# A factored recommendation model on one core: another order for the last tile, and the mirror of the outer weights added in another place of the first step

## The chip, the core and the metric

The kernel runs on one core of one Trainium2 chip. The metric is the device time of one execution in microseconds (us). Five engines matter: TensorE (PE; its weight loads are PEld), VectorE (DVE), ScalarE (ACT), GpSimd (POOL) and SyncE (SP, which issues most of the transfers). Each runs its own list of instructions in order; semaphores join them.

## The reference

For 2048 samples, 32 embedding rows of 64 numbers are looked up in 32 tables of 6250 rows. Three products with learned weights give 256 features, and a small network follows:

```python
emb = tables[jnp.arange(F)[None, :], sparse]          # B x 32 x 64
Lz = jnp.einsum('bfe,dfe->bd', emb, Wz) + bz
inner = jnp.einsum('bie,bje->bij', emb, emb)
Lp_inner = jnp.einsum('bij,dij->bd', inner, Wpi) + bpi
s = emb.sum(axis=1)
outer = s[:, :, None] * s[:, None, :]
Lp_outer = jnp.einsum('bij,dij->bd', outer, Wpo) + bpo
L1 = Lz + Lp_inner + Lp_outer + B1
deep_x = jnp.concatenate([L1, dense], axis=1)
h = jnp.tanh(deep_x @ W1 + b1)
h = jnp.tanh(h @ W2 + b2)
out = (h @ W3 + b3)[:, 0]
```

All of it is in 32-bit floats, apart from one split table .

## The kernel before

**Tiles and steps.** The samples are cut into 16 tiles of 128. POOL gathers 30 of the 32 fields of each tile with one indirect transfer per field (`emb<-tables`, L238), 480 in all, in four quarters of a tile (8, 8, 8 and 6 fields). The other two ("hot") fields are fetched on PE: `spread_quotients` (L311) sends row numbers across the partitions, `mark_hot` (L538, DVE) makes one-hot masks, `fetch_exact` (L318, float table `hot_raw`, tiles 0 and 1) or `fetch_hot` (L326, table split in three bfloat16 parts, tiles 2 to 15) multiplies them by the table, and `pick_hot` (L547, L551, DVE) takes the row. The splitting of the table is shared by ACT (L691, L697, L702) and DVE (L486, L492) during tile 0.

**A tile's work.** Each quarter is transposed on PE (`transposes`, L253, into the bank `ps_t`), copied by DVE (`quarter_in`, L559, to `linT`), and spread by ACT (`spread_quarter`, L685, to `xg`). DVE sums the fields (`quarter_sum`, `sum_quarters`, giving `s_half`), and PE completes the sum s (`sum_halves`, L260, in `s_bank`). `grams` g = 0 to 3 (L275) make the inner products in `ps_g`; half of each is moved out by DVE (`gram_lo`) and half by ACT (`gram_hi`), both on L439. `contract_linear` (L282), `contract_inner` (L290) and `contract_outer` (L297) add the three products with the weights in one bank.

**The outer product.** ACT copies s to `s_twice` (L727), SP stores it to `s_scratch` in DRAM and reads it back rotated, two transfers of together 1.06 MB, into `rot_pairs` (L223). DVE multiplies that by s (`form_pairs`, L579 and L581). As s_i s_j is symmetric, only half of the rotations are made, and the weights come in two arrays, `wpo_a` and its mirror `wpo_b`, whose sum is what `contract_outer` needs. ACT copies the mirror to a PSUM bank in 8 pieces (`mirror_to_psum`, L715) and DVE adds each to `wpo_sb` (`add_mirror`, L505), once, in the first step.

**Order.** `step(t)` is written out by hand for each engine: tile t is transposed, tile b = t - 1 is contracted, and tile x = t - 2 goes through `contract_outer`, `turn_l1` (a transposition, L305), `bias_l1` (DVE, L591) and the three layers (L333 and L336, L343, L349; their activations on ACT are L732, L737, L741). The order on PE in the last step and behind it is:

```python
                if last:
                    transposes(t, parity, use, 2)
                    contract_outer(b)
                    turn_l1(b)
                    contract_linear(t, parity, 0, KQ)
...
                transposes(t, parity, use, 3)
```

Of the kernel before, what the change touches and what calls it, by code (L numbers as in the profile page):

```python
# [13 lines left out]
P = 128  # L14
# [5 lines left out]
def build_rec(nc, sparse_t, dense_t, tables, wz_t, wpi_t, wpo_a, wpo_b, w1, w2, w3,  # L20
# [29 lines left out]
    with ExitStack() as ctx:  # L50
# [6 lines left out]
        def sem(name):  # L57
# [48 lines left out]
        wpo_mirror = hot_raw[:].rearrange("p n a c -> p (n a c)")[:, 0:NR * D1].rearrange("p (c n) -> p c n", n=D1)  # L106
        exact_one_hot = xg[:, 1].rearrange("p b f -> p (b f)")[:, 0:NH * C1 * TB].rearrange(
            "p (n a b) -> p n a b", n=NH, a=C1)
# [9 lines left out]
        HOT_PS = [ps_hot[:, (n + 1) * 512:(n + 1) * 512 + HC] for n in range(NH)]  # L118
        ps_l1 = pb("ps_l1", [P, 4, TB])
# [5 lines left out]
        ps_sum = [ps_mlp, s_bank]  # L125
# [3 lines left out]
        PIECES = NH * C1  # L129
        ps_y = ps_mlp[0:1, DH + 1, :]  # L130
# [20 lines left out]
        mirror_loaded = sem("mirror_loaded")  # L151
# [20 lines left out]
        rot_loaded = sem("rot_loaded")  # L172
        pairs_ready = sem("pairs_ready")
# [20 lines left out]
        def _(sp):  # L194
# [12 lines left out]
            sp.dma_start(wpo_sb[:], wpo_a).then_inc(wpo_loaded, DMA_INC)  # L207
            sp.dma_start(w1_sb[:], w1[0:D1, :].rearrange("(c p) n -> p c n", p=P)).then_inc(mlp_loaded, DMA_INC)
# [6 lines left out]
            with sp.Fori(0, NT) as t:  # L215
                sp.wait_ge(s_ready, t + 1)
                sp.dma_start(s_dram, s_twice[:]).then_inc(s_stored, DMA_INC)
                sp.wait_ge(s_stored, (t + 1) * DMA_INC)
                for h in range(2):
                    chunks = NR - h  # L220
                    src = bass.AP(tensor=s_dram.tensor, offset=h * TB,
                                  ap=[[TB, E], [2 * TB, chunks], [1, TB]])
                    sp.dma_start(s_rot[h * E:(h + 1) * E, 0:chunks, :], src).then_inc(rot_loaded, DMA_INC)  # L223
            sp.wait_ge(y_ready, 1 + NT)
# [19 lines left out]
        def _(pe):  # L244
# [48 lines left out]
            def contract_outer(t):  # L293
                pe.wait_ge(pairs_ready, t + 1)
                for c in range(NR):
                    k = P if c < NR - 1 else E
# [4 lines left out]
            def turn_l1(t):  # L301
                pe.wait_ge(l1_copied, t + 1)
                pe.wait_ge(y_ready, t + 1)
                for d in range(DH):
                    mm = nc.tensor.transpose(ps_mlp[:, d, :], l1_rows[:, d * P:(d + 1) * P], id_sb[:])  # L305
                mm.then_inc(l1_turned, 1)

            def spread_quotients(t):
                pe.wait_ge(quot_ready, t + 1)
                for n in range(NH):  # L310
                    mm = nc.tensor.matmul(ps_g[:, 0, n, :], quot_now[:, n:n + 1].to_broadcast([P, P]),  # L311
# [3 lines left out]
            def fetch_exact(t, n):  # L315
                pe.wait_ge(one_hot_ready, t * NH + n + 1)
                for a in range(C1):
                    mm = nc.tensor.matmul(HOT_PS[n], exact_one_hot[:, n, a, :], hot_raw[:, n, a, :],  # L318
# [3 lines left out]
            def fetch_hot(t, n):  # L322
# [5 lines left out]
                mm.then_inc(hot_fetched, 1)  # L328

# [21 lines left out]
            def step(t, parity, use, first=False, last=False):  # L351
# [13 lines left out]
                contract_linear(b, before, 6, 10)  # L365
                transposes(t, parity, use, 0)
# [11 lines left out]
                if last:  # L378
                    transposes(t, parity, use, 2)
                    contract_outer(b)  # L380
                    turn_l1(b)
                    contract_linear(t, parity, 0, KQ)
# [7 lines left out]
            spread_quotients(0)  # L390
            pe.wait_ge(hot_loaded, NH * DMA_INC)
# [4 lines left out]
            spread_quotients(1)  # L396
# [9 lines left out]
            pe.wait_ge(wpo_summed, SUM_STEPS)  # L406
# [5 lines left out]
            t, parity = NT - 1, 1  # L412
            layer1(t - 1)
# [14 lines left out]
            layer1(t)  # L428
# [19 lines left out]
        def _(dve):  # L448
# [51 lines left out]
            def add_mirror(lo, hi):  # L500
                for i in range(lo, hi):
                    dve.wait_ge(wpo_loaded, DMA_INC)
# [31 lines left out]
            def mark_hot(t):  # L534
                dve.wait_ge(quot_spread, t + 1)
                for n in range(NH):
                    marks = exact_one_hot if isinstance(t, int) and t < 2 else one_hot
                    nc.vector.tensor_tensor(marks[:, n], ps_g[:, 0, n, :].unsqueeze(1).to_broadcast([P, C1, TB]),  # L538
# [3 lines left out]
            def pick_hot(t, parity, n):  # L542
# [4 lines left out]
                nc.vector.tensor_tensor(picked[:, n], HOT_PS[n].rearrange("p (c e) -> p c e", e=E),  # L547
# [35 lines left out]

            def copy_l1(t):
# [3 lines left out]
            def bias_l1(t):  # L588
                dve.wait_ge(l1_turned, t + 1)
                for d in range(DH):  # L590
# [3 lines left out]
            def step(t, parity, first=False, last=False):  # L594
# [9 lines left out]
                gram_lo(b, 1)  # L604
                gram_lo(b, 2)
                gram_lo(b, 3)
# [9 lines left out]
                if first:  # L616
                    add_mirror(2, 6)
                if last:
                    quarter_in(t, parity, 2)
                    copy_l1(b)  # L620
                    quarter_sum(t, parity, 2)
                    bias_l1(b)
                else:
# [3 lines left out]
                    if first:  # L627
                        add_mirror(6, SUM_STEPS)
                    quarter_sum(t, parity, 2)
                quarter_in(t, parity, 3)  # L630
                quarter_sum(t, parity, 3)
# [3 lines left out]
            mark_hot(0)  # L635
            take_high(0)
            take_high(1)
            split_pieces(2, 4)
            next_quotients(1)
# [6 lines left out]
            mark_hot(1)  # L646
# [23 lines left out]
            form_pairs(NT - 1)  # L670
# [4 lines left out]
        def _(act):  # L675
# [33 lines left out]
            def mirror_to_psum(lo, hi):  # L709
                act.wait_ge(mirror_loaded, DMA_INC)  # L710
                act.wait_ge(pairs_ready, 1)
# [16 lines left out]

            def tanh1(t):
# [14 lines left out]
            def step(t, parity, first=False):  # L744
# [9 lines left out]
                if not first:  # L754
                    tanh1(x)
# [113 lines left out]
```

## Time and profile before

| | us |
|---|---|
| median of 3 runs | 653.0 (652.93 to 656.34) |
| the profiled execution | 653.59 |
| its span | 651.8 |
| PE busy | 603.2 (93%) |
| POOL busy | 453.8 (70%) |
| DVE busy | 390.9 (60%) |
| ACT busy | 350.9 (54%) |

The span runs from the first to the last instruction. PE is busy in nearly all of it, except in the first tile and step and behind the last step. POOL's transfers have 0.30 us between them that count as idle, so its list of gathers is nearly as long as the kernel although its busy share is 70%. The clock that TensorE was granted is 0.973 of the full one on the mean.

### The profile page before, as it was taken

How to read it: one execution, taken by the hardware profiler on the slowest of the kernel's cores; microseconds unless marked ns; L12 is line 12 of the kernel's file. 1: busy time of each engine (PE TensorE's matmuls, PEld its weight loads, DVE VectorE, ACT ScalarE, POOL GpSimd, SP SyncE). 2: the span in 40 equal slices, each digit the busy share in tenths (PEclk: the TensorE clock that was granted, in tenths of full speed). 3: DMA queues.
4: the chain of work that ended last, by engine and by line, in shares of the span. 5: the costliest groups of instructions: out<-in, count | busy, mean ns of one | idle time of the engine just before them, and what ended most of it. 6: DMA issues, size and time to landing. Idle time of an engine off the chain costs nothing.

```text
span 651.8 us, 10541 instructions
## 1 busy us (share of the span) xinstructions
PE 603.2 (93%) x3684; PEld 459.7 (71%) x3684; DVE 390.9 (60%) x904; ACT 350.9 (54%) x888; POOL 453.8 (70%) x484
## 2 busy tenths in 40 slices
PE   0974768999999999999999999999999999999987
PEld 0434636868786877878786877778787878778765
DVE  4577374847565665848475665748476665647260
ACT  0676443736464555737464645637464645637450
POOL 6777777777777777777777777777777777777000
PEclk9986978999999999999999999999999999999988
DMA  8934933736363553636363554636373644636040
GB/s 264 367 29 41 221 27 30 94 27 98 27 94 29 69 55 42 81 26 97 26 97 27 64 58 41 82 27 96 26 97 26 80 44 45 79 31 95 4 72 1
DMA packets 54618, 46.23 MB, mean 71 GB/s; under 512 B 9379, under 2 KB 46131, under 8 KB 53811
## 3 DMA queue, kind: packets, MB, share of 16 engines
q0 software_dynamic: 15360, 15.76, 28.9%
q1 hardware_dynamic: 39092, 27.98, 20.2%
q10 hardware_dynamic: 144, 2.23, 1.0%
q8 instruction: 11, 0.18, 0.1%
q14 instruction: 11, 0.09, 0.0%
HBM read 44.87 MB, written 1.06 MB: 70 GB/s over the span
## 4 chain that ended last, share of the span: by engine, by line
PE 88%; DMA 5%; DVE 4%; ACT 2%; issue 1%; SPq 1%; DVEq 0%; ACTq 0%
PE ps_l L297 19%; PE ps_g L326 17%; PE ps_l L282 17%; PE ps_g L275 10%; PE ps_l L290 8%; PE ps_t L253 4%; PE ps_mlp L336 3%; DMA rot_pairs<-s_scratch 3%; PE ps_g L318 2%; PE ps_mlp L333 2%; DMA hot_raw<-hot_t 2%; PE s_bank L260 2%; PE ps_mlp L343 1%; ACT xg L685 1%; PE ps_mlp L305 1%
## 5 line engine op out<-in xcount | busy, mean ns | idle before, releaser
L238 POOL DMA_INDIRECT emb<-tables,base_and_raw x480 | 453.6, 945 | 149.1 <-issue 144.7
L685 ACT COPY xg<-linT 64x256 f32<-64x256 f32 x256 | 162.6, 635 | 141.2 <-DVE linT L559 138.3
L439 DVE COPY gram<-ps_g 32x64 f32<-32x64 f32 x512 | 136.8, 267 | 43.9 <-PE ps_g L275 37.4
L439 ACT COPY gram<-ps_g 32x64 f32<-32x64 f32 x512 | 137.8, 269 | 32.9 <-PE ps_g L275 27.2
L297 PE MATMUL ps_l<-wpo_sb,rot_pairs 128*128 128x256 f32 (+1 forms) x544 | 125.0, 386 | 2.6 <-DVE wpo_sb L505 2.6
L326 PE MATMUL ps_g<-hot_tab,one_hot 128*128 128x448 bf16 x588 | 117.8, 357 | 9.5 <-DVE one_hot L538 9.5
L282 PE MATMUL ps_l<-wz_sb,linT 128*128 128x256 f32 x512 | 124.5, 386 | 0.0
L297 PEld LDWEIGHTS ps_l<-wpo_sb,rot_pairs 128*128 128x128 f32 (+1 forms) x544 | 102.0, 192 | 21.1 <-issue 8.2
L282 PEld LDWEIGHTS ps_l<-wz_sb,linT 128*128 128x128 f32 x512 | 92.5, 191 | 15.3 <-issue 3.4
L326 PEld LDWEIGHTS ps_g<-hot_tab,one_hot 128*128 128x128 bf16 x588 | 58.0, 99 | 62.0 <-DVE one_hot L538 9.9
L563 DVE TENSOR_REDUCE s_part<-xg 128x64 f32<-128x512 f32 x64 | 43.6, 681 | 54.8 <-ACT xg L685 54.8
L275 PE MATMUL ps_g<-xg 64*128 64x128 f32 x1024 | 71.5, 286 | 0.0
L275 PEld LDWEIGHTS ps_g<-xg 64*128 64x128 f32 x1024 | 62.4, 192 | 8.6 <-issue 5.5
L547 DVE TENSOR_TENSOR picked<-ps_g,rest_mask 128x448 f32<-128x448 f32 x32 | 19.9, 623 | 72.6 <-PE ps_g L326 72.6
L290 PE MATMUL ps_l<-wpi_sb,gram 128*128 128x256 f32 x256 | 59.7, 387 | 2.4 <-DVE gram L439 2.4
L290 PEld LDWEIGHTS ps_l<-wpi_sb,gram 128*128 128x128 f32 x256 | 48.6, 195 | 8.9 <-DVE gram L439 2.6
L559 DVE COPY linT<-ps_t 128x512 f32<-128x512 f32 x64 | 43.9, 686 | 14.1 <-PE ps_t L253 12.8
L579 DVE TENSOR_TENSOR rot_pairs<-rot_pairs,s_bank 128x2048 f32<-128x2048 f32 x16 | 36.5, 2282 | 12.6 <-DMA rot_pairs<-s_scratch 12.5
L253 PE MATMUL ps_t<-id_sb,emb 128*128 128x128 f32 x256 | 38.4, 273 | 0.0
L253 PEld LDWEIGHTS ps_t<-id_sb,emb 128*128 128x128 f32 x256 | 32.0, 141 | 8.8 <-issue 1.5
L318 PE MATMUL ps_g<-hot_raw,xg 128*128 128x448 f32 x56 | 26.4, 631 | 11.7 <-DMA hot_raw<-hot_t 6.8
L727 ACT COPY s_twice<-s_bank 128x128 f32<-128x128 f32 x16 | 4.3, 266 | 50.2 <-PE s_bank L260 50.2
(66 smaller groups left out, 325.6 us busy)
## 6 DMA issues: line engine op xcount, KB each, us to landing
rot_pairs<-s_scratch SPq DMA_DIRECT2D x16, 544.0 KB
rot_pairs<-s_scratch SPq DMA_DIRECT2D x16, 512.0 KB
emb<-tables,base_and_raw POOLq DMA_INDIRECT x480, 3.3
hot_raw<-hot_t SPq DMA_DIRECT2D x2, 1568.0 KB, 10.4
wpo_sb<-wpo_a SPq DMA_DIRECT2D x1, 2176.0 KB, 25.3
hot_raw<-wpo_b ACTq DMA_DIRECT2D x1, 2176.0 KB, 12.9
wz_sb<-wz_t SPq DMA_DIRECT2D x1, 2048.0 KB, 17.4
wpi_sb<-wpi_t SPq DMA_DIRECT2D x1, 1024.0 KB, 20.0
```

Of the source, the lines that this page charges most:

```text
L238: nc.gpsimd.indirect_dma_start(out=emb[:, parity, c, :], out_offset=None, in_=rows, in_offset=bass.IndirectOffsetOnAxis(ap=row_of[:, t * F ...
L253: mm = nc.tensor.transpose(ps_t[:, k, :], emb[:, parity, c:c + 2, :].rearrange("p c e -> p (c e)"), id_sb[:])
L275: mm = nc.tensor.matmul(ps_g[:, g % 2, h * GQ + i, :], x, x, start=True, stop=True)
L282: nc.tensor.matmul(l1_out, linT[:, parity, k, :], wz_sb[:, k, :], start=(k == 0), stop=False)
L290: mm = nc.tensor.matmul(l1_out, gram[:, j, :], wpi_sb[:, j, :], start=False, stop=False)
L297: mm = nc.tensor.matmul(l1_out, pairs[0:k, c, :], wpo_sb[0:k, c, :], start=False, stop=(c == NR - 1))
L318: mm = nc.tensor.matmul(HOT_PS[n], exact_one_hot[:, n, a, :], hot_raw[:, n, a, :], start=(a == 0), stop=(a == C1 - 1))
L326: mm = nc.tensor.matmul(HOT_PS[n], one_hot[:, n, a, :], hot_tab[:, n, part, a, :], start=(a == 0 and part == 0), stop=(a == C1 - 1 and par ...
L439: last = copy(dst, src)
L559: nc.vector.tensor_copy(linT[:, parity, ks, :], ps_t[:]).then_inc(lin_ready, 1)
L563: nc.vector.reduce_sum(s_part[:, j, :], xg[:, parity, :, j * CQ:(j + 1) * CQ], AX_X).then_inc(part_ready, 1)
L685: last = nc.scalar.copy(xg[g * E:(g + 1) * E, parity, :, f0:f0 + KQ], src.rearrange("p k b -> p b k"))
```

## The change

Of the start: the mirror `wpo_b` was loaded by ACT in the middle of the first step into the room of `hot_raw`. Now SP loads it among the weights, into the room of `rot_pairs`. Its 8 pieces are copied and added between the gram moves of the first step (ACT and DVE), through `ps_mlp` and `ps_t` in place of `ps_mlp` and `s_bank`. The rotated sums of tile 0 can be loaded only when the mirror has been used, so SP waits for the eighth addition, and so does PE before it transposes into `ps_t`. `form_pairs` of tile 0 stands behind the second `quarter_in`. The masks of the hot rows of tile 1 get rooms of their own (`linT`, and other slots of `ps_g`) and are made at once behind those of tile 0.

Of the end: in the last step, quarter 3 is transposed ahead of `turn_l1`. Behind it `sum_halves` stands directly behind gram 0, grams 2 and 3 come sooner among the linear products, the rotated sums of the last tile are loaded and multiplied in three parts (chunks 0 to 6, 6 to 12, 12 to 17), the dense part of layer one is computed ahead of `contract_inner` in the bank `ps_t`, and of the last `bias_l1` one half is done by ACT (from `s_bank`) beside DVE.

```diff
-        exact_one_hot = xg[:, 1].rearrange("p b f -> p (b f)")[:, 0:NH * C1 * TB].rearrange(
-            "p (n a b) -> p n a b", n=NH, a=C1)
+        wpo_mirror = rot_pairs[:].rearrange("p a c n -> p (a c n)").rearrange("p (c n) -> p c n", n=D1)
+        EXACT = 2
...
-        ps_sum = [ps_mlp, s_bank]
+        ps_sum = [ps_mlp, ps_t]
...
+        ROUNDS = [(0, 6), (6, 12), (12, NR)]
+        ps_last = ps_t
...
             sp.dma_start(wpo_sb[:], wpo_a).then_inc(wpo_loaded, DMA_INC)
+            sp.dma_start(wpo_mirror, wpo_b).then_inc(wpo_loaded, DMA_INC)
...
+            def rotate_sums(t):
                 sp.wait_ge(s_ready, t + 1)
                 sp.dma_start(s_dram, s_twice[:]).then_inc(s_stored, DMA_INC)
                 sp.wait_ge(s_stored, (t + 1) * DMA_INC)
+                if isinstance(t, int) and t == 0:
+                    sp.wait_ge(wpo_summed, SUM_STEPS)
...
+            for r, (lo, hi) in enumerate(ROUNDS):
+                for h in range(2):
+                    chunks = min(hi, NR - h) - lo
...
+            def last_dense():
+                for m in range(DH):
+                    nc.tensor.matmul(ps_last[:, m, :], w1_dense[:, m * P:(m + 1) * P], dense_sb[:, (NT - 1) * TB:],
+                                     start=(m == 0), stop=False)
+
+            def last_layer1():
+                pe.wait_ge(l1_ready, NT)
+                for k in range(DH):
+                    if k == 1:
+                        pe.wait_ge(upper_l1_ready, 1)
+                    for m in range(DH):
+                        mm = nc.tensor.matmul(ps_last[:, m, :], w1_sb[:, k, m * P:(m + 1) * P], l1[:, k, :],
+                                              start=False, stop=(k == DH - 1 and m == DH - 1))
+                mm.then_inc(layer1_done, 1)
...
                 contract_linear(b, before, 6, 10)
+                if first:
+                    pe.wait_ge(wpo_summed, SUM_STEPS)
                 transposes(t, parity, use, 0)
...
             grams(t, parity, 0)
+            sum_halves(t)
             grams(t, parity, 1)
-            sum_halves(t)
             layer2(t - 1)
-            contract_linear(t, parity, 2 * KQ, 3 * KQ)
+            contract_linear(t, parity, 2 * KQ, 10)
+            grams(t, parity, 2)
             layer3(t - 1)
-            grams(t, parity, 2)
-            contract_linear(t, parity, 3 * KQ, FH)
+            contract_linear(t, parity, 10, 13)
             grams(t, parity, 3)
+            contract_linear(t, parity, 13, FH)
+            last_dense()
...
+                for g in range(1, NQ):
+                    if first:
+                        add_mirror(2 * g - 2, 2 * g)
+                    gram_lo(b, g)
+                if first:
+                    add_mirror(2 * NQ - 2, SUM_STEPS)
                 quarter_in(t, parity, 0)
-                form_pairs(b)
+                if not first:
+                    form_pairs(b)
+                quarter_in(t, parity, 1)
                 if first:
-                    add_mirror(0, 2)
-                quarter_in(t, parity, 1)
+                    form_pairs(b)
...
+            def bias_upper_l1():
+                act.wait_ge(l1_turned, NT)
+                nc.scalar.activation(l1[:, 1, :], s_bank[:, 1, :], ACT.Identity,
+                                     bias=l1_bias[:, 1:2]).then_inc(upper_l1_ready, 1)
```

The first place is DVE's list in the first step. The names are `gram` (the moves of the grams), `wpo_sb` (the addition of a piece of the mirror, from `ps_mlp`, `s_bank` or `ps_t`), `linT` (`quarter_in`), `rot_pairs` (`form_pairs`) and `one_hot` (`mark_hot` for tile 2). Before:

```order
L439 COPY gram<-ps_g 32x2x4x8 x32
L559 COPY linT<-ps_t 128x512
L579 TENSOR_TENSOR rot_pairs<-rot_pairs,s_bank 128x2048
L581 TENSOR_TENSOR rot_pairs<-rot_pairs,s_bank 64x128
L505 TENSOR_TENSOR wpo_sb<-wpo_sb,ps_mlp 128x512
L505 TENSOR_TENSOR wpo_sb<-wpo_sb,s_bank 128x512
L559 COPY linT<-ps_t 128x512
L538 TENSOR_TENSOR one_hot<-ps_g,quot_sb 128x896 x2
```

and in the changed kernel:

```order
L555 TENSOR_TENSOR wpo_sb<-wpo_sb,ps_mlp 128x512
L555 TENSOR_TENSOR wpo_sb<-wpo_sb,ps_t 128x512
L489 COPY gram<-ps_g 32x2x4x8 x8
L555 TENSOR_TENSOR wpo_sb<-wpo_sb,ps_mlp 128x512
L555 TENSOR_TENSOR wpo_sb<-wpo_sb,ps_t 128x512
L612 COPY linT<-ps_t 128x512 x2
L632 TENSOR_TENSOR rot_pairs<-rot_pairs,s_bank 128x2048
L634 TENSOR_TENSOR rot_pairs<-rot_pairs,s_bank 64x128
L590 TENSOR_TENSOR one_hot<-ps_g,quot_sb 128x896 x2
```

All eight additions (the last four are shown) now stand between and behind the gram moves, ahead of `form_pairs`; before, six of them stood behind it.

The second place is PE's list behind the last step's `contract_outer` (L297 before, L324 now). The names are `ps_t<-id_sb,emb` (`transposes`), `ps_mlp<-id_sb,l_rows` (`turn_l1`), `ps_l<-wz_sb` (`contract_linear`), `ps_g<-xg` (`grams`), `s_bank` (`sum_halves`) and `ps_l<-wpi_sb` (`contract_inner`). Before, from the grams on:

```order
L275 MATMUL ps_g<-xg 128x128 x16
L260 MATMUL s_bank<-s_half,stack_sb 128x64 x2
L343 MATMUL ps_mlp<-h,w_sb 128x128 x2
L282 MATMUL ps_l<-wz_sb,linT 128x256 x4
L349 MATMUL ps_mlp<-h,w_sb 1x128
L275 MATMUL ps_g<-xg 128x128 x8
L282 MATMUL ps_l<-wz_sb,linT 128x256 x4
L275 MATMUL ps_g<-xg 128x128 x8
L290 MATMUL ps_l<-wpi_sb,gram 128x256 x8
```

and in the changed kernel:

```order
L297 MATMUL ps_g<-xg 128x128 x8
L282 MATMUL s_bank<-s_half,stack_sb 128x64 x2
L297 MATMUL ps_g<-xg 128x128 x8
L390 MATMUL ps_mlp<-h,w_sb 128x128 x2
L304 MATMUL ps_l<-wz_sb,linT 128x256 x2
L297 MATMUL ps_g<-xg 128x128 x8
L396 MATMUL ps_mlp<-h,w_sb 1x128
L304 MATMUL ps_l<-wz_sb,linT 128x256 x3
L297 MATMUL ps_g<-xg 128x128 x8
L304 MATMUL ps_l<-wz_sb,linT 128x256 x3
L364 MATMUL ps_t<-dense_y,w_dense 128x128 x2
L312 MATMUL ps_l<-wpi_sb,gram 128x256 x8
```

The sums now stand behind the first gram instead of the second, gram 2 stands two linear products sooner and gram 3 one sooner, and three linear products and the two dense products stand between the last gram and `contract_inner`.

The third place is SP's list around the rotated sums of tile 0. In the changed kernel, with what each waits for:

```order
L224 DMA s_scratch<-s_twice 128x128 [waits s_ready]
L232 DMA rot_pairs<-s_scratch 64x17x128 [waits wpo_summed,s_stored]
L232 DMA rot_pairs<-s_scratch 64x16x128
L235 UNCONDITIONAL_BRANCH
L235 ISA
```

The same two transfers waited before for `s_stored` alone.

## Rows read from the trace of the kernel before

**Rows 1.** The page, its first line.

```profile
span 651.8 us, 10541 instructions
```

**Rows 2.** Chain that ended last, 50 to 112 us: start us, us, what.

```profile
63.52 17.41 DMA rot_pairs<-s_scratch
80.95 2.29 DVE rot_pairs L579
...
86.10 1.01 DVE one_hot L538
87.15 6.13 PE ps_g L326 x21
...
100.74 9.48 PE ps_l L297 x34
```

**Rows 3.** The page's transfers: out<-in, queue, count, KB, us to landing.

```profile
hot_raw<-wpo_b ACTq DMA_DIRECT2D x1, 2176.0 KB, 12.9
```

**Rows 4.** Timeline of SP: start us, us, the transfers' issue.

```profile
113.78 1.30 SPq L223 DMA_DIRECT2D rot_pairs<-s_scratch  x2
...
623.57 1.34 SPq L223 DMA_DIRECT2D rot_pairs<-s_scratch  x2
```

**Rows 5.** Timeline of DVE: start us, us, what, [idle before <-releaser].

```profile
44.43 0.69 DVE L559 COPY linT<-ps_t 128x512 f32<-128x512 f32 x1 [0.23 <-PE ps_t L253]
...
61.54 4.55 DVE L439 COPY gram<-ps_g 32x64 f32<-32x64 f32 x16 [3.22 <-PE ps_g L275]
...
84.81 0.68 DVE L505 TENSOR_TENSOR wpo_sb<-wpo_sb,s_bank 128x512 f32<-128x512 f32 x1
...
123.87 2.29 DVE L579 TENSOR_TENSOR rot_pairs<-rot_pairs,s_bank 128x2048 f32<-128x2048 f32 x1 [0.67 <-DMA rot_pairs<-s_scratch]
...
631.53 2.29 DVE L579 TENSOR_TENSOR rot_pairs<-rot_pairs,s_bank 128x2048 f32<-128x2048 f32 x1 [1.71 <-DMA rot_pairs<-s_scratch]
```

**Rows 6.** Timeline of ACT in the first step.

```profile
84.04 0.58 ACT L715 COPY s_bank<-hot_raw 128x512 f32<-128x512 f32 x1
```

**Rows 7.** Timeline of PE in the first step.

```profile
58.40 1.09 PE L260 MATMUL s_bank<-s_half,stack_sb 128*128 128x64 f32 x4 [8.30 <-DVE s_half L570]
...
97.53 0.60 PE L253 MATMUL ps_t<-id_sb,emb 128*128 128x128 f32 x4
```

**Rows 8.** Stretches: us, length, PE busy (x), granted clock, DMA share, GB/s.

```profile
102.00:103.00 1.00, 1.00 (x4) 0.50 0.37 25
...
631.00:631.50 0.50, 0.50 (x3) 0.50 0.00 0
...
648.00:648.50 0.50, 0.50 (x3) 0.50 0.00 0
```

**Rows 9.** Timeline of PE behind the last transposes of quarter 2.

```profile
603.23 0.60 PE L253 MATMUL ps_t<-id_sb,emb 128*128 128x128 f32 x4
...
611.88 0.44 PE L305 MATMUL ps_mlp<-id_sb,l_rows 128*128 128x128 f32 x2 [0.52 <-DVE l_rows L586]
...
629.96 5.38 PE L290 MATMUL ps_l<-wpi_sb,gram 128*128 128x256 f32 x16 [2.41 <-DVE gram L439]
635.17 7.70 PE L297 MATMUL ps_l<-wpo_sb,rot_pairs 128*128 128x256 f32 x34
...
644.52 0.48 PE L333 MATMUL ps_mlp<-dense_y,w_dense 16*128 16x128 f32 x2 [0.70 <-DVE l L591]
...
647.42 1.11 PE L343 MATMUL ps_mlp<-h,w_sb 128*128 128x128 f32 x4 [0.72 <-ACT h L732]
```

**Rows 10.** Timeline of ACT behind the last step.

```profile
619.46 2.24 ACT L439 COPY gram<-ps_g 32x64 f32<-32x64 f32 x8 [1.00 <-PE ps_g L275]
...
627.59 2.22 ACT L439 COPY gram<-ps_g 32x64 f32<-32x64 f32 x8 [0.51 <-PE ps_g L275]
```

**Rows 11.** The last gather on POOL, and the page's row of all gathers.

```profile
602.21 0.94 POOL L238 DMA_INDIRECT emb<-tables,base_and_raw  x1 [0.30 <-issue]
...
emb<-tables,base_and_raw POOLq DMA_INDIRECT x480, 3.3
```

More of the change, by code:

```diff
@@ L172, in build_rec @@
         rot_loaded = sem("rot_loaded")
+        round_loaded = [sem(f"round_loaded{r}") for r in range(len(ROUNDS))]
+        upper_l1_ready = sem("upper_l1_ready")
         pairs_ready = sem("pairs_ready")
@@ L293, in contract_outer @@
             def contract_outer(t):
-                pe.wait_ge(pairs_ready, t + 1)
+                last = isinstance(t, int) and t == NT - 1
+                if not last:
+                    pe.wait_ge(pairs_ready, t + 1)
                 for c in range(NR):
+                    for r, (lo, _) in enumerate(ROUNDS):
+                        if last and c == lo:
+                            pe.wait_ge(pairs_ready, t + 1 + r)
                     k = P if c < NR - 1 else E
@@ L412, in _ @@
             t, parity = NT - 1, 1
+            turn_l1(t - 1)
+            contract_linear(t, parity, 0, KQ)
             layer1(t - 1)
@@ L582, in form_pairs, with form_last_pairs @@
                                         ALU.mult).then_inc(pairs_ready, 1)
+            def form_last_pairs():
+                for r, (lo, hi) in enumerate(ROUNDS):
+                    dve.wait_ge(round_loaded[r], 2 * DMA_INC)
+                    whole = min(hi, NR - 1)
+                    mm = nc.vector.tensor_tensor(pairs[:, lo:whole, :], s_rot[:, lo:whole, :],
+                                                 ps_s.unsqueeze(1).to_broadcast([P, whole - lo, TB]), ALU.mult)
+                    if hi == NR:
+                        mm = nc.vector.tensor_tensor(pairs[0:E, NR - 1, :], s_rot[0:E, NR - 1, :], ps_s[0:E, :],
+                                                     ALU.mult)
+                    mm.then_inc(pairs_ready, 1)
             def copy_l1(t):
@@ L589, in bias_l1 @@
                 dve.wait_ge(l1_turned, t + 1)
-                for d in range(DH):
+                for d in range(1 if isinstance(t, int) and t == NT - 1 else DH):
                     last = nc.vector.tensor_scalar(l1[:, d, :], ps_mlp[:, d, :], l1_bias[:, d:d + 1], None, ALU.add)
@@ L626, in step @@
                     pick_hot(t + 1, 1 - parity, 1)
-                    if first:
-                        add_mirror(6, SUM_STEPS)
                     quarter_sum(t, parity, 2)
                 quarter_in(t, parity, 3)
+                if last:
+                    bias_l1(b)
                 quarter_sum(t, parity, 3)
@@ L635, in _ @@
             mark_hot(0)
+            next_quotients(1)
+            mark_hot(1)
             take_high(0)
@@ L669, in _ @@
                 gram_lo(NT - 1, g)
-            form_pairs(NT - 1)
+            form_last_pairs()
             copy_l1(NT - 1)
@@ L747, in step @@
                 gram_hi(b, 0)
-                if first:
-                    act.wait_ge(hot_split, PIECES)
-                    act.wait_ge(hot_fetched, 2 * NH)
-                    act.dma_start(wpo_mirror, wpo_b).then_inc(mirror_loaded, DMA_INC)
-                gram_hi(b, 1)
-                gram_hi(b, 2)
-                if not first:
-                    tanh1(x)
-                gram_hi(b, 3)
+                for g in range(1, NQ):
+                    if first:
+                        mirror_to_psum(2 * g - 2, 2 * g)
+                    if not first and g == NQ - 1:
+                        tanh1(x)
+                    gram_hi(b, g)
+                if first:
+                    mirror_to_psum(2 * NQ - 2, SUM_STEPS)
                 if not first:
```

78 lines of the change are left out of this document (40 added, 38 removed).

## The prediction

> **What bounds the kernel now.** I read the chain of work that ended last first. From about 110 us to the end it is PE, step after step without a wait, and these steps are the same list before and after the change, so I cost them at nothing. What is left is the first step, where the chain leaves PE, and the stretch behind the last step. The span is 651.8 us [rows 1] and the profiled execution took 653.59, so 1.8 lie outside the span; it stands 0.6 above the median of 653.0. I count differences in the trace and take them from the median.
>
> In the first step the chain runs: rotated sums of tile 0 in flight for 17.41 us until 80.93, `form_pairs`, additions, `mark_hot`, `fetch_hot` of tile 2 from 87.15, a pause before 100.74, and `contract_outer` of tile 0, which takes 9.48 and ends at 110.22 [rows 2]. The same work takes 7.70 at the end of the kernel [rows 9]. The difference of 1.78 is the clock: the granted one is 0.50 at 102, so 1.2 GHz instead of 2.4 [rows 8]. Ahead of it PE had stood still from 98.13 (its last transposes, 97.53 plus 0.60 [rows 7]) to 100.74, which is 2.6 us, for the last addition to `wpo_sb`.
>
> At the end, PE waits 0.52 for `l_rows` before `turn_l1`, 2.41 for the last moved gram before `contract_inner`, and 0.70 and 0.72 between the layers [rows 9].
>
> A second list is nearly as long as PE's: POOL's gathers follow each other without a wait, the last begins at 602.21 and a gather lands 3.3 after it begins [rows 11], so at 605.5. Quarter 2 of the last tile is complete six gathers of 1.25 (0.94 and a pause of 0.30) earlier, at 598.0, and PE transposes it at 603.23 [rows 9]. So PE may become at most 5.2 us earlier before this list stops it.
>
> **The first step, part by part.**
>
> The masks of tile 1 move into a time when DVE waits for the table, so they cost nothing; without that cover the two masks would cost 1.0 each [rows 2]. What they free is small: DVE is then busy with ACT's pieces of the table, not with PE. The one wait that goes is 0.23 at 44.43, for transposes that now come sooner [rows 5]. With the handoff I take 0.3, so `sum_halves` of tile 0 begins at 58.1 instead of 58.40 [rows 7].
>
> The mirror. The gram moves begin at 61.54 [rows 5], now at 61.24. DVE's list is four groups of moves of 2.28 (half of 4.55 for two [rows 5]) and eight additions of 0.60 (0.68 each, begun every 0.60): 9.1 + 4.8 = 13.9. Each pair of additions needs copies by ACT, 0.58 each [rows 6], which ACT makes while DVE moves or adds; only in the first group does DVE wait for one whole copy with its handoff, 0.7, and later ones cost 0.1 to 0.2 each, 0.4 together. So the last addition ends at 61.24 + 13.9 + 0.7 + 0.4 = 76.2. PE waits for it before it transposes quarter 0 of tile 1. That wait of some 5 us costs nothing by itself: behind it PE has about 8 us of work, and is done near 84, still ahead of `mark_hot`. What does stand behind it is SP: the rotated sums can only be asked for at 76.3.
>
> The rotation. In tile 0 it took 17.41 [rows 2], beside the 2.2 MB of the mirror, which took 12.9 [rows 3]. That transfer is gone from here (it now rides with the weights, long before it is needed). In the second tile, beside gathers alone, from issue to `form_pairs` it took 123.87 - 113.78 = 10.1; in the last one, without gathers, 631.53 - 623.57 = 8.0 [rows 4, 5]. Gathers run in the first step, so I take 10.1: `form_pairs` begins at 86.4 instead of 80.95. It takes 2.5 with its short second part; then comes `mark_hot` at once, with 1.05 to PE's start (86.10 to 87.15 [rows 2]). So `fetch_hot` of tile 2 begins at 86.4 + 2.5 + 1.05 = 89.95, which is 2.8 later than before. This is the step that speaks against the change.
>
> What comes back: from this start to the end of the transposes of quarter 3 it took 98.13 - 87.15 = 10.98, so they end at 100.9. No addition is left to wait for; the pause of 2.6 is gone, and with it the slow clock. `contract_outer` takes 7.70 and ends at 108.6, against 110.22. The first step gains **1.6**.
>
> **The end, part by part.**
>
> Quarter 3 is transposed while DVE copies `l_rows`, so the wait of 0.52 [rows 9] is filled and gram 0 is ready 0.5 sooner. ACT bounds what follows: from 619.46 it moves four halves of grams with a copy of the sums and two small activations between them, until 627.59 + 2.22 = 629.81, with one wait of 0.51 for the last gram [rows 10]. Gram 3 now comes sooner on PE than ACT is free, so this wait goes as well. `contract_inner` begins 0.5 + 0.5 = **1.0** sooner, at about 628.95.
>
> The gap before it: PE is now busy with its list until about 627.55 - 0.5 + 0.9 (the two dense products, 0.48 each) = 627.9 or a little less, so the gap falls from 2.41 to 1.1 to 1.3. Does it still bring the slow clock, whose price is 1.78? A gap of 2.41 did (0.50 at 631) and so did the gaps of 0.70 and 0.72 with little work between them (0.50 at 648) [rows 8, 9]. I take the slow clock as the likelier, three to two. The Trainium skill (TensorE: Matmul & The Clock Gate, Part 1) has the clock fall only after a real stretch of idleness, which this gap is not: by it the 1.78 comes back, and the result is the first rival below. The fall at 648, behind two short gaps, speaks against it.
>
> The loads in three parts: the sums are ready about 0.5 sooner, and six issues of about 0.67 replace two. Before, the pairs were complete at 634.0 (631.53 plus 2.5), 1.2 ahead of `contract_outer` at 635.17 [rows 5, 9]. In three parts only the first is needed at its start, so it stays off the path: nothing.
>
> The layers: of four plus two products before `tanh1` the two dense ones are gone, 0.42 each from start to start: 0.8. Halving DVE's `bias_l1` saves 0.3 of the 0.70 that PE waits [rows 9], as ACT does the other half in time for the third product. Together **1.1**.
>
> Sum: 1.6 + 1.0 + 1.1 = 3.7, and 653.0 - 3.7 = **649.3 us** (0.57% faster). For this case alone 648.5 to 650.5, as handoffs were estimated in each term.
>
> **The rivals.**
>
> First, the clock stays at 2.4 GHz before `contract_inner`: 1.8 more, **647.5**. 25 in 100.
>
> Second, the rotation of tile 0 lands as fast as the last one, in 8.0: `fetch_hot` begins at 87.9 and the first step gains 3.7: **647.2**. Against it: gathers run. 7 in 100.
>
> Third, the change doesn't do what it says at the start: the alternation of ACT and DVE costs 1.5 to 2 more than I counted (each of the eight handoffs 0.2 more), the last addition comes at 78, and the first step gains nothing; or a slow clock follows anyway. Only the end is left: **651** to 652. 20 in 100.
>
> Fourth, the other side: what made the rotation of tile 0 slow was not the mirror's transfer. Then it takes 17.4 again, `fetch_hot` begins 7.3 later than I say, the first step loses 5.7, and the result is 653.0 + 5.7 - 2.1 = **656.6**. It decides from 17 us on (10.1 + 3.7 + 3.2). For it: the second tile's 10.1 was measured in another place. Against it: 3.2 MB moved in that stretch before and 1.06 now. 6 in 100.
>
> The gathers as a new bound (5.2 us of room, 1.6 used, at most 3.7) are excluded in all these cases.
>
> **How the numbers follow.** The forecast has 42 in 100. The three faster cases and the slower ones leave 8 in 10 between 646.9 and 652.2. Measurements of this kernel tell about 0.5% from no change, which is 3.3 us, at 649.7. Faster by more than that: 32 of the 42, and the first two rivals, 64. Within it: 10 of the 42 and the third, 30. Slower: 6.
>
> **What would show it.** In the profile after: the last addition to `wpo_sb` at 76.2; `form_pairs` of tile 0 at 86.4; `fetch_hot` at 90.0, no wait before the first `contract_outer`, which takes 7.7 and ends at 108.6; the steps behind it as long as before; `contract_inner` after a gap of 1.1 to 1.3, 5.4 long if the clock fell and 3.6 (5.38 - 1.78) if not; the layers from `l_rows` to the end 1.1 shorter. Wrong would make it: a rotation longer than 12, a pause of PE over 2 us elsewhere, or gathers that land later because the mirror is loaded beside the first ones.

## The result and the profile after

The changed kernel takes **646.16 us** (median of 4, 644.85 to 647.49) against 652.96 for the kernel before: 0.9886 of it, 95% interval 0.9858 to 0.9915. In a second set of runs it was 645.44 against 653.15, 0.9872 (0.9844 to 0.9900). The forecast was 649.3, with a range from 646.9: the kernel gained 6.8, almost twice the 3.7 that the sum had given. The profiled execution of the changed kernel took 644.85, its span is 643.0, 8.8 below that of [rows 1]; it is the fastest of its four, so the parts below add up to 8.8 and not to 6.8.

The page of the changed kernel, its first line and the clock granted in 40 slices (each digit is a slice, in tenths of full speed):

```profile
span 643.0 us, 10544 instructions
...
PEclk9985899999999999999999999999999999999999
```

The chain that ended last, in the first step (start us, us, what), which answers to [rows 2]:

```profile
74.43 1.29 DVE wpo_sb L555 x2
75.81 0.66 SPq L232
76.51 9.40 DMA rot_pairs<-s_scratch
85.98 2.16 issue
88.14 0.27 DVE rot_pairs L634
88.41 1.01 DVE one_hot L590
89.47 4.15 PE ps_g L358 x21
93.62 0.44 PE ps_t L275 x4
94.05 3.97 PE ps_g L358 x21
98.03 0.44 PE ps_t L275 x4
98.46 7.54 PE ps_l L324 x34
106.00 0.59 PE s_bank L282 x4
```

The rotated sums are asked for at 75.81 and in use at 85.98; `fetch_hot` of tile 2 begins at 89.47, 2.3 later than before, takes 4.15 instead of 6.13, and nothing is waited for before `contract_outer`, which ends at 106.00 instead of 110.22. (In the kernel before, all eight additions stood behind `form_pairs`, not six of them; the last one is what its `contract_outer` waited 2.61 for.) The timeline of PE shows what lies ahead of it:

```profile
75.77 1.12 PE L275 MATMUL ps_t<-id_sb,emb 128*128 128x128 f32 x4 [5.04 <-DVE wpo_sb L555]
76.68 4.92 PE L304 MATMUL ps_l<-wz_sb,linT 128*128 128x256 f32 x12
...
82.32 3.62 PE L312 MATMUL ps_l<-wpi_sb,gram 128*128 128x256 f32 x16
89.47 4.15 PE L358 MATMUL ps_g<-hot_tab,one_hot 128*128 128x448 bf16 x21 [3.53 <-DVE one_hot L590]
```

PE stands still 5.04 for the last addition, and behind that pause it pays for the slow clock too: the granted clock is 0.50 from 75 to 81 us, and the twelve records of linear products take 4.92, where they took 2.76 in the kernel before. It has time there, since the masks for `fetch_hot` come later still. The slow stretch uses up a part of that time: PE is done at 85.94 and stands still only 3.53 ahead of `fetch_hot`, where it had stood 9.5. Behind the last step, which answers to [rows 9]:

```profile
599.01 0.60 PE L275 MATMUL ps_t<-id_sb,emb 128*128 128x128 f32 x4
...
607.07 0.66 PE L275 MATMUL ps_t<-id_sb,emb 128*128 128x128 f32 x4
607.66 0.44 PE L333 MATMUL ps_mlp<-id_sb,l_rows 128*128 128x128 f32 x2
...
624.80 3.69 PE L312 MATMUL ps_l<-wpi_sb,gram 128*128 128x256 f32 x16 [0.75 <-ACT gram L489]
628.33 7.70 PE L324 MATMUL ps_l<-wpo_sb,rot_pairs 128*128 128x256 f32 x34
...
637.43 1.16 PE L373 MATMUL ps_t<-l,w_sb 128*128 128x128 f32 x8 [0.45 <-DVE l L655]
639.30 0.71 PE L390 MATMUL ps_mlp<-h,w_sb 128*128 128x128 f32 x4 [0.72 <-ACT h L804]
```

`contract_inner` follows a gap of 0.75 and takes 3.69 instead of 5.38. The stretches there (us, length, PE busy, granted clock, DMA share, GB/s) show that the clock stayed at 2.4 GHz through the gap, in `contract_inner` and in the second layer, where in both it had been 1.2 [rows 8]:

```profile
624.00:624.50 0.50, 0.06 (x1) 1.00 1.24 210
...
625.00:625.50 0.50, 0.50 (x3) 1.00 0.81 143
...
639.50:640.00 0.50, 0.50 (x4) 1.00 0.00 0
```

The difference of the two spans by place:

| stretch | before | after | gained | forecast |
|---|---|---|---|---|
| start to the end of the first `contract_outer` | 110.22 | 106.00 | 4.2 | 1.6 |
| from there to the last quarter 2 | 493.01 | 493.01 | 0 | 0 |
| quarter 2 to `contract_inner` | 26.73 | 25.79 | 0.9 | 1.0 |
| `contract_inner` to `contract_outer` | 5.21 | 3.53 | 1.7 | 0 |
| `contract_outer` to the end | 16.63 | 14.67 | 2.0 | 1.1 |

### The profile page after: what moved, and what is told of

Same layout as the page of the kernel before. It is cut to its first block, busy times and chain, and to the rows that moved or that the text cites. A ratio compares the mean times of both kernels' runs of the same rounds, so it can differ in the third digit from the quotient of the medians.

```text
span 643.0 us, 10544 instructions
## 1 busy us (share of the span) xinstructions
PE 601.3 (94%) x3684; PEld 458.7 (71%) x3684; DVE 390.6 (61%) x905; ACT 350.5 (55%) x889; POOL 453.4 (71%) x484
## 4 chain that ended last, share of the span: by engine, by line
PE 86%; ACT 4%; DVE 4%; DMA 3%; issue 2%; SPq 1%; DVEq 0%
PE ps_l L324 19%; PE ps_g L358 17%; PE ps_l L304 16%; PE ps_g L297 10%; PE ps_l L312 8%; PE ps_t L275 4%; PE ps_mlp L383 3%; DMA hot_raw<-hot_t 2%; PE ps_mlp L380 2%; ACT gram L489 2%; ACT xg L750 2%; DMA rot_pairs<-s_scratch 1%; PE s_bank L282 1%; PE ps_g L350 1%; PE ps_mlp L390 1%
## 5 line engine op out<-in xcount | busy, mean ns | idle before, releaser
L304 PE MATMUL ps_l<-wz_sb,linT 128*128 128x256 f32 x512 | 127.0, 392 | 0.0
L324 PE MATMUL ps_l<-wpo_sb,rot_pairs 128*128 128x256 f32 (+1 forms) x544 | 123.2, 382 | 0.0
L358 PE MATMUL ps_g<-hot_tab,one_hot 128*128 128x448 bf16 x588 | 115.8, 352 | 3.5 <-DVE one_hot L590 3.5
L324 PEld LDWEIGHTS ps_l<-wpo_sb,rot_pairs 128*128 128x128 f32 (+1 forms) x544 | 100.8, 190 | 17.8 <-issue 5.3
L304 PEld LDWEIGHTS ps_l<-wz_sb,linT 128*128 128x128 f32 x512 | 94.2, 194 | 16.2 <-issue 3.6
L297 PE MATMUL ps_g<-xg 64*128 64x128 f32 x1024 | 72.1, 286 | 0.2 <-DVE gram L489 0.2
L297 PEld LDWEIGHTS ps_g<-xg 64*128 64x128 f32 x1024 | 62.6, 192 | 9.2 <-issue 6.0
L312 PE MATMUL ps_l<-wpi_sb,gram 128*128 128x256 f32 x256 | 58.0, 379 | 0.7 <-ACT gram L489 0.7
L632 DVE TENSOR_TENSOR rot_pairs<-rot_pairs,s_bank 128x2048 f32<-128x2048 f32 x15 | 34.2, 2281 | 5.1 <-DMA rot_pairs<-s_scratch 5.1
L604 DVE TENSOR_REDUCE emb<-picked 128x64 f32<-128x448 f32 x32 | 29.7, 927 | 1.1
```

The lines of the kernel that those rows point to most:

```text
L297: mm = nc.tensor.matmul(ps_g[:, g % 2, h * GQ + i, :], x, x, start=True, stop=True)
L304: nc.tensor.matmul(l1_out, linT[:, parity, k, :], wz_sb[:, k, :], start=(k == 0), stop=False)
L312: mm = nc.tensor.matmul(l1_out, gram[:, j, :], wpi_sb[:, j, :], start=False, stop=False)
L324: mm = nc.tensor.matmul(l1_out, pairs[0:k, c, :], wpo_sb[0:k, c, :], start=False, stop=(c == NR - 1))
L358: mm = nc.tensor.matmul(HOT_PS[n], one_hot[:, n, a, :], hot_tab[:, n, part, a, :], start=(a == 0 and part == 0), stop=(a == C1 - 1 and par ...
L632: nc.vector.tensor_tensor(pairs[:, 0:NR - 1, :], s_rot[:, 0:NR - 1, :], ps_s.unsqueeze(1).to_broadcast([P, NR - 1, TB]), ALU.mult)
```

## The experiments

Each was timed beside the kernel before; "medians" are of all its executions. Of single executions of one kernel some differ by 3 us and more, so the cause is read from the profiles and the medians say how much of it stays.

**The two halves apart.** `start_only` is the changed kernel with the end of the kernel before, `end_only` the other way round.

> The start of the change alone; the end is that of the kernel before (as one part of the rotated sums, old order, old layers). Theory A (the excess over the forecast is the clock): the first step gains 4.2 us, of which 2.0 because fetch_hot of tile 2 runs at 2.4 GHz (about 4.1 us instead of 6.1) and 1.8 in contract_outer; about 648.8. Rival B (fetch_hot ran faster by chance of the profiled execution only): the gain varies from run to run between 2.2 and 4.2, so 649 to 651.

> The end of the change alone; the start is that of the kernel before. Theory A: the end gains 4.5 us where the clock stays at 2.4 GHz through contract_inner and the layers, 2.1 where it doesn't; runs between 648.5 and 651. Rival B (the end's gain hangs on what the start does): less than 2.

Measured: `start_only` 650.34 against 653.73, 0.9944 (0.9919 to 0.9968); `end_only` 648.46, 0.9916 (0.9884 to 0.9948). The halves gain 3.4 and 5.3, together 8.7, within their intervals the 7 to 8 of the whole: neither needs the other. The median of `start_only` is not theory A's 648.8; it lies among rival B's 649 to 651. That of `end_only` is at the lower end of theory A's range. From the timelines of PE of `start_only`:

```profile
88.62 4.15 PE L358 MATMUL ps_g<-hot_tab,one_hot 128*128 128x448 bf16 x21 [3.11 <-DVE one_hot L588]
...
625.23 5.38 PE L312 MATMUL ps_l<-wpi_sb,gram 128*128 128x256 f32 x16 [2.42 <-DVE gram L487]
```

and of `end_only`:

```profile
85.41 5.98 PE L356 MATMUL ps_g<-hot_tab,one_hot 128*128 128x448 bf16 x21 [9.45 <-DVE one_hot L587]
...
627.22 3.69 PE L310 MATMUL ps_l<-wpi_sb,gram 128*128 128x256 f32 x16 [0.83 <-ACT gram L486]
```

Each slow place goes with the half that shortens its gap, and stays with the other. In the profile of `start_only` the layers at the end ran slow as well (18.1 from the start of `contract_outer` to the end, against 16.6 [rows 1, 9]), which took back 1.4 of what the start had gained.

**The gaps filled, nothing else changed.** Extra products whose results nobody uses keep PE at work in the kernel before.

```diff
+            def fill(room, count):
+                for _ in range(count):
+                    nc.tensor.matmul(room, id_sb[:], wz_sb[:, 0, :], start=True, stop=True)
...
+                    if first:
+                        fill(ps_hot[:, 3 * 512:3 * 512 + D1], 21)
                     fetch_hot(t + 1, 0)
...
+            fill(ps_hot[:, 0:D1], 6)
             pe.wait_ge(wpo_summed, SUM_STEPS)
```

(that is `fill_first`; `fill_last` has five of them into `ps_t` ahead of the last `grams_moved`).

> The kernel before, with 21 extra products (9.1 us) into the free fourth bank of ps_g ahead of fetch_hot of tile 2 and 6 (2.6 us) ahead of the first contract_outer, results unused. Theory A: fetch_hot of tile 2 takes 4.1 instead of 6.1 and contract_outer 7.7 instead of 9.5, together 3.9 less, so about 649. Rival C: both stay as long as they were, 653.

> The kernel before, with 5 products into the free bank ps_t (2.2 us of extra work on PE, results unused) in the gap ahead of the last contract_inner; no step moves. Theory A: contract_inner takes 3.6 instead of 5.4 and the kernel gains 1.7 (651.3) though it has more work. Rival C (contract_inner was slow for another reason, such as operands just written by DVE and ACT): no gain, 653.

Measured: `fill_first` 650.61 against 653.73, 0.9951 (0.9928 to 0.9975), with 12 us more work on PE and no step moved. Its timeline:

```profile
86.52 4.13 PE L326 MATMUL ps_g<-hot_tab,one_hot 128*128 128x448 bf16 x21
...
98.24 7.79 PE L297 MATMUL ps_l<-wpo_sb,rot_pairs 128*128 128x256 f32 x34
```

The same instructions on the same data take 4.13 and 7.79 instead of 6.13 and 9.48. Rival C is gone. By the medians the gain is 3.1, of the 3.9 forecast. `fill_last` was 653.46, 0.9982 (0.9955 to 1.0009), no difference that can be told, though its `contract_inner` is as fast as forecast:

```profile
629.07 3.69 PE L290 MATMUL ps_l<-wpi_sb,gram 128*128 128x256 f32 x16
633.12 7.80 PE L297 MATMUL ps_l<-wpo_sb,rot_pairs 128*128 128x256 f32 x34 [0.36 <-DVE rot_pairs L586]
...
646.26 1.23 PE L343 MATMUL ps_mlp<-h,w_sb 128*128 128x128 f32 x4 [0.71 <-ACT h L737]
```

The 1.7 came (3.69 for 5.38) and part of it went again: `contract_outer` now waits 0.36 for the pairs, which the slow clock had hidden, so that from the start of `contract_inner` to that of `contract_outer` 1.2 is left (4.05 for 5.21). In this execution the layers ran slow from the middle of the first one on, where before only those behind `tanh1` had, which took another 1.0; `before_again` below had the same without any filling. The forecast of 1.7 for the whole kernel was a miss by the median, which fell by 0.3; the interval, from 2.9 faster to 0.6 slower, excludes neither 1.2 nor nothing.

**The gap made longer again.** `gap_back` puts the last three linear products and the dense ones behind `contract_inner`.

```diff
-            contract_linear(t, parity, 13, FH)
-            last_dense()
             grams_moved(t)
             contract_inner(t)
+            contract_linear(t, parity, 13, FH)
+            last_dense()
```

> The changed kernel with its last three linear products and the two dense products of the last tile put behind contract_inner instead of ahead of it, so the gap ahead of contract_inner grows from 0.75 to 2.9 us. The moved work is 2.2 us on the path that ends last. Theory A: the slow clock comes back as well, 1.7 more, so 3.9 slower than the changed kernel (650). Rival D (the clock has nothing to do with the gap): 2.2 slower (648.3), contract_inner stays 3.7 long.

Measured: 648.79 against 645.44 for the changed kernel beside it, 3.4 slower, and from its timeline:

```profile
623.55 6.72 PE L312 MATMUL ps_l<-wpi_sb,gram 128*128 128x256 f32 x16 [2.85 <-ACT gram L489]
```

The gap of 2.85 brings the slow clock back; it costs 3.0 in this execution, where nearly the whole of `contract_inner` is slow, more than the 1.7 before. The median, 3.4 slower, lies between theory A's 3.9 and rival D's 2.2. Over its ten executions the mean granted clock ran from 0.970 to 0.983, against 0.978 to 0.984 for the changed kernel, so the slow clock may be missing in some of them; only the profiled one (0.973) can be looked into.

**One part of the end undone at a time**, from the changed kernel:

> The changed kernel with its last layers as before: dense products behind l1, both halves of bias_l1 on DVE, all in ps_mlp. By the prediction 1.1 us slower than the changed kernel; the gap ahead of contract_inner grows to about 1.4, and if that brings the slow clock back (theory A allows it), up to 1.8 more.

> The changed kernel with the rotated sums of the last tile loaded and multiplied in one part. The prediction had the three parts at nothing. By it: no difference. Rival G (with contract_inner at 3.5, the pairs come last): the sums land 8.0 after 619.0, pairs are ready at 629.5, contract_outer waits 1.2 for them.

> The changed kernel with grams, sums and linear products of the last tile in the old order (quarter 3 still ahead of turn_l1). By the prediction 0.5 slower for ACT's wait for gram 3; the gap ahead of contract_inner is 1.3 longer, about 2.0, so theory A expects the slow clock in part of the executions, up to 1.7 more.

> The changed kernel with quarter 3 of the last tile transposed behind turn_l1 and four linear products, as before. By the prediction 0.5 slower.

Their medians were 646.66, 647.35, 647.22 and 645.66 (the kernel before: 653.44; ratios 0.9895, 0.9899, 0.9911 and 0.9884, with intervals of some 0.002 to either side), against 645.4 to 646.2 for the changed kernel in other sets: too close to rank by time. From the timelines of PE, one row of `tail_back`, `one_part` and `grams_back` each:

```profile
627.26 3.69 PE L312 MATMUL ps_l<-wpi_sb,gram 128*128 128x256 f32 x16 [1.38 <-ACT gram L488]
```

```profile
630.70 7.80 PE L324 MATMUL ps_l<-wpo_sb,rot_pairs 128*128 128x256 f32 x34 [1.44 <-DVE rot_pairs L644]
```

```profile
625.22 3.69 PE L312 MATMUL ps_l<-wpi_sb,gram 128*128 128x256 f32 x16 [1.82 <-DVE gram L488]
```

Gaps of 1.38 and 1.82 left the clock at 2.4 GHz: what theory A allowed there did not come. What each part is worth can be read from the stretches of the table above. `tail_back` has the old layers at 2.4 GHz and takes 16.01 from the start of `contract_outer` to the end, against 14.67: the new layers save 1.3 in work and waits. `grams_back` takes 26.33 from quarter 2 to `contract_inner`, and `q3_back`, where the old wait of 0.52 ahead of `turn_l1` is back, 26.26, against 25.79: 0.5 each, as expected. With one part, `contract_outer` waits 1.44 for the pairs, as rival G had it, and begins 5.12 behind `contract_inner` instead of 3.53: the three parts are worth 1.6 once `contract_inner` is fast.

**The changed kernel again.**

> The changed kernel itself, in more rounds: the clock is the only thing that I know to vary between its executions. Theory A: median 645 to 647, spread 3 us or so, with contract_inner at 3.7 in most of them.

Measured: 643.44 to 647.32, median 645.44. In its profile `contract_inner` took 3.69, but `fetch_hot` was slower than in the first:

```profile
88.80 5.78 PE L358 MATMUL ps_g<-hot_tab,one_hot 128*128 128x448 bf16 x21 [4.79 <-DVE one_hot L590]
```

So the gap ahead of `fetch_hot`, 3.0 to 5.1 us in eight profiles of kernels with this start, brings the slow clock in some executions and not in others: 4.15 behind gaps of 3.0 to 3.5 (five profiles), 5.6 to 5.8 behind 4.7 to 5.1 (three). The rotation makes most of the difference between the gaps: from its issue to `form_pairs` it took 9.4 to 10.1 in the five and 10.8 to 11.2 in the three. That is rival B in part: how fast `fetch_hot` runs does vary between executions, and it goes with the length of the gap.

**That gap filled.** `after_fill` has 8 extra products there.

> The changed kernel with 8 extra products (3.5 us, results unused) into the free fourth bank of ps_g ahead of fetch_hot of tile 2, where PE waits 3.5 to 4.8 us. In one profile of the changed kernel fetch_hot took 4.15 us, in another 5.78. Theory A: with the gap filled it takes 4.15 in every execution, the median falls by 0 to 1 (644.9) and the slow end of the spread goes. Rival H (the spread comes from elsewhere): nothing changes.

Measured: 645.04 (643.3 to 646.04), 0.9872 (0.9850 to 0.9893). `fetch_hot` took 4.14, in the one execution that was profiled. The ratio to the kernel before is the same as without the filling (0.9872), so no gain can be told. The upper end of the spread came down from 647.3 to 646.0; with six executions each this is not enough to say that the spread is the clock's alone. Its trace shows something else:

```profile
606.48 0.66 PE L275 MATMUL ps_t<-id_sb,emb 128*128 128x128 f32 x4 [0.23 <-DMA emb<-tables,base_and_raw]
```

The last gather began at 603.13 in this execution, 1.15 later than in the first profile of the changed kernel (601.98), and PE waited for it: with the start 1.0 shorter (105.0 for 106.0) the gathers were the bound here already.

**The kernel before again**, one execution.

> The kernel before once more, for a second trace. Theory A: the three slow places (fetch_hot of tile 2, the first contract_outer, the last contract_inner) are slow again, since their gaps are the same, and the layers at the end are slow in a part of the executions.

It took 655.45. From its timeline:

```profile
86.94 6.77 PE L326 MATMUL ps_g<-hot_tab,one_hot 128*128 128x448 bf16 x21 [8.77 <-DVE one_hot L538]
...
101.17 9.48 PE L297 MATMUL ps_l<-wpo_sb,rot_pairs 128*128 128x256 f32 x34 [2.61 <-DVE wpo_sb L505]
```

```profile
630.37 5.38 PE L290 MATMUL ps_l<-wpi_sb,gram 128*128 128x256 f32 x16 [2.39 <-DVE gram L439]
...
645.38 1.22 PE L336 MATMUL ps_mlp<-l,w_sb 128*128 128x128 f32 x4
```

All three slow places are there, and its first layer is slow from the second product on, where in the other trace the slow clock came only behind `tanh1`.

**What bounds it next.** `early_rot` lets SP load the rotated sums of tile 0 after the fifth addition, since the room of `s_rot` overlaps only the first five pieces of the mirror:

```diff
-                    sp.wait_ge(wpo_summed, SUM_STEPS)
+                    sp.wait_ge(wpo_summed, 5)
```

> The changed kernel with SP waiting for the fifth addition instead of the eighth before it loads the rotated sums of tile 0 (their room overlaps only the first five pieces of the mirror). Theory E (the gathers are the next bound): the first step gains about 3 us, contract_outer of tile 0 ends near 103, but PE then waits for the gather of the last tile's quarter 2, and the kernel gains only 1 (645.2). Rival F (gathers have more room than their landing of 3.3 us says): all 3, 643.

Measured: **643.08** (643.02 to 643.60), 0.9844 (0.9818 to 0.9869), the best of all, 2.4 below the changed kernel beside it, with the narrowest spread. The number is rival F's, not theory E's 645.2. From its timeline of PE:

```profile
85.51 4.15 PE L358 MATMUL ps_g<-hot_tab,one_hot 128*128 128x448 bf16 x21 [0.27 <-DVE one_hot L590]
...
94.34 7.70 PE L324 MATMUL ps_l<-wpo_sb,rot_pairs 128*128 128x256 f32 x34
```

```profile
597.00 0.66 PE L275 MATMUL ps_t<-id_sb,emb 128*128 128x128 f32 x4 [1.15 <-DMA emb<-tables,base_and_raw]
...
605.39 0.66 PE L275 MATMUL ps_t<-id_sb,emb 128*128 128x128 f32 x4 [0.20 <-DMA emb<-tables,base_and_raw]
```

The first step gained 4.0 more (102.0 for 106.0), but PE now waits for the gathers of quarters 2 and 3, the last of which lands 3.3 after 602.05, at 605.4. So the mechanism of theory E holds, and its size was wrong: quarter 2 was ready for PE at 597.00, 1.0 sooner than the prediction's 598.0, and the room ahead of the gathers was 6.2 (603.23 to 597.00) instead of 5.2. What the start gains beyond this point is lost in front of the last gathers.

`early_q2` and `early_q2_copy` transpose quarter 2 of the last tile behind `contract_outer`:

> As early_rot, and in the last step quarter 2 is transposed behind contract_outer instead of ahead of it. Theory E: now the last gather is the bound (605.5 by its landing), PE waits for quarter 3, and the gain over the changed kernel is 1.5 to 2 (644.4). Rival F: 3 or more.

> As early_q2, but DVE copies l_rows first and takes both last quarters in before it sums any, so that nobody stands behind a sum that waits for ACT. Theory E (the last gather is the bound once the first step is short): quarter 3 is transposed just behind the landing of the last gather as in early_rot, and the time is that of early_rot, 643, within 0.5. Rival F: quarter 2 out of the way gives 1 to 3 more (641).

`early_q2` took 648.68, a miss by 4: I had moved quarter 2 and not looked at what is queued behind it on DVE. There `quarter_sum` of quarter 2 waits for ACT's spread, and the copy of `l_rows` stands behind it. PE waits 2.92, and the linear products behind the wait run at 1.2 GHz, 3.62 for the 1.89 that eight records take elsewhere:

```profile
609.14 0.69 PE L333 MATMUL ps_mlp<-id_sb,l_rows 128*128 128x128 f32 x2 [2.92 <-DVE l_rows L650]
609.62 3.62 PE L304 MATMUL ps_l<-wz_sb,linT 128*128 128x256 f32 x8
```

With the copy and both intakes ahead of the sums, `early_q2_copy` took 643.74 (0.9859, 0.9836 to 0.9881), and its row of quarter 3 is

```profile
605.47 0.66 PE L275 MATMUL ps_t<-id_sb,emb 128*128 128x128 f32 x4 [1.30 <-DMA emb<-tables,base_and_raw]
```

PE arrives 1.3 early and begins no sooner than in `early_rot` (605.47, 605.39). The last gather is the bound in both orders of quarter 2, and rival F's 641 did not come.

## Why the prediction was wrong

**Which steps were right.** The last addition at 76.2 (75.7), the rotation of 10.1 (85.94 - 75.81), `fetch_hot` from 89.95 (89.47), no wait before the first `contract_outer` and 7.7 for it, the steps unchanged, 1.0 up to `contract_inner` (0.9): the layout of both ends was read to 0.5 us. The fourth rival, a rotation of 17 again, is gone: without the mirror's transfer beside it, it took 10.1, and 9.4 to 11.2 in the nine profiles with this start and the wait for eight additions. The gathers did not land later for the mirror's load either (the last began at 601.98, before at 602.21).

**The step that failed first** is the one after `fetch_hot` begins: "from this start to the end of the transposes of quarter 3 it took 10.98, so they end at 100.9". That duration was read behind a pause of 9.5 and held 2.0 us of slow clock. Measured, it is 9.0 (98.46 - 89.47) in the profile of the changed kernel. I carried the duration over and did not ask which pause it would now stand behind.

The pause that I had in my own numbers ("done near 84", start at 89.95) was one of 6, and behind pauses of 4.7 to 5.1 the three profiles that had them show 5.6 to 5.8 for `fetch_hot` and 10.4 to 10.7 for the whole stretch, near my 10.98. In the profile of the changed kernel the pause came out at 3.53, and behind pauses of 3.0 to 3.5 `fetch_hot` took 4.15 in all five. Half a us of the difference from 6 is the earlier start of `fetch_hot`; the rest is a term that I had put at nothing, "That wait of some 5 us costs nothing by itself": behind that wait the clock was slow, PE's work took 10.2 (75.77 to 85.94) and not "about 8", and so the next pause was shorter. No step of the prediction has this. The gain of 2.0 is in the profile's excess; in other executions, with a longer rotation, it is 0.3 to 0.5.

**The second** is "I take the slow clock as the likelier, three to two" for the gap ahead of `contract_inner`. Gaps of 0.72 to 1.82 before it left the clock up in all eleven profiles that had such a gap, gaps of 2.39 to 2.85 brought it down in all five. This is 1.7, and it was the first rival, which was given 25 in 100. The evidence that turned me was the slow clock at 648, behind gaps of 0.70 and 0.72. That comes in the layers of some executions and not of others of the same gaps, and behind a stretch of other work; it did not carry over. The row at 648 was the wrong neighbour: the nearer case was the same instruction, behind 2.41. Neither row showed what a gap of 1.2 does.

The Trainium skill (TensorE: Matmul & The Clock Gate, Part 1) has the clock fall only after real idleness, which speaks for the first rival and its 647.5. For the short gaps the runs agree. For long ones they do not bear the section out as closely: behind 2.39 us the clock was already slow.

**The third** is a term mis-sized: the layers gained 2.0, not 1.1. Work and waits gained 1.3 (0.45 for the 0.70 waited, four products for six; `tail_back` shows the same 1.3); the rest, 0.6, is the clock again, 0.71 and 0.38 for 1.11 and 0.59.

**Right by its premise only:** "in three parts ... it stays off the path: nothing". It was so with a `contract_inner` of 5.4. With one of 3.7 the pairs in one part come 1.44 late (`one_part`). The first rival should have carried this as a condition: without the three parts nearly nothing of its 1.8 would have been left, as `contract_outer` begins 5.12 behind `contract_inner` there, against 5.21 in the kernel before.

In sum: forecast 3.7; 0.6 more from the layout of the start and 0.2 from that of the layers; and 2.0, 1.7 and 0.6 for the clock. With what was rounded off this is the 8.8 between the two profiled spans. On the medians, 6.8 to 7.7 came. That the rest is missing because the clock is slow in part of the executions fits the three profiles with a slow `fetch_hot`, but was not shown for executions without a profile.

## What to carry to other kernels

A gap on TensorE had two prices in these traces: its length and, from 2.4 us on and not always, the slow clock in the work behind it. The slow clock behind one gap also moves the start of the next. When an edit moves or shortens a gap, take both out of every duration used in the sum: a duration read behind a long pause is not that of the instruction. When one term shrinks, ask at once what it was hiding: here the pairs 1.4 behind it, and, at the end of a list of gathers that never pauses, 6.2 us of room of which the start used 4.2 (in `after_fill` none was left).

A room that is shared in part need only be waited for in part: waiting for five additions instead of eight was one number, and took another 2.4 us off.

## What the runs showed of the hardware

Of this chip's clock, by the granted clock and by how long the same instructions took:

- Gaps of 2.39 to 2.85 us ahead of `contract_inner` (five profiles) and of 2.61 ahead of the first `contract_outer` (four) had 1.2 GHz in the work behind them, at a cost of 1.7 to 3.0 us; so had the one of 2.92 in `early_q2`. Gaps of 0.72 to 1.82 ahead of `contract_inner` left it at 2.4 GHz in eleven of eleven.
- Behind the pause of 5.0 for the last addition, the linear products took 4.2 to 5.0 instead of 2.76 in all twelve profiles with this start.
- Ahead of `fetch_hot`, pauses of 3.0 to 3.5 left the clock up in five of five profiles, 4.7 to 5.1 had it down in three of three, and 8.5 to 9.5 in four of four.
- The length of the gap is not all: 3.5 did no harm there, and 2.4 to 2.9 did elsewhere. The pauses of 3.0 to 3.5 came some 5 us behind a slow stretch, but the 2.61, which did bring the slow clock, came 6 to 7 us behind one too. What decides between them was not settled.
- Among the layers, with gaps of 0.5 to 0.7, the same list ran at either clock from one execution to the next.

Kernels with the same work spread over 2 to 7 us. `early_rot`, which waits for the gathers, spread over 0.6 in five executions; `early_q2_copy`, which waits for them too, over 2.25, and its second layer ran slow in its profile. So the wait for the gathers can take up only what varies ahead of it, and that it made the narrow spread is not shown.
